# Attention slots reordered: Wo centred on the chip, output layer norm and residual in one pass from PSUM

### Which function is being tuned?

```python
def layernorm(x):                       # no scale, no shift
    m, v = mean(x, -1), var(x, -1)
    return (x - m) / sqrt(v + 1e-5)

def attention(x):                       # 16 sequences x 2048 tokens x 1024, 16 heads of 64
    q, k, v = x @ Wq.T, x @ Wk.T, x @ Wv.T          # split in heads
    k = k / max(norm(k), 1e-12)
    k_bar = mean(k, -1)
    rho = (1 - sigmoid(W_lambda * k_bar + b_lambda)) * sigmoid(W_gamma * k_bar + b_gamma)
    S = 0
    for t in range(T):
        S = rho[t] * S + (1 - rho[t]) * outer(v[t], k[t])
        y[t] = q[t] @ S
    return y @ Wo.T

x = x + layernorm(attention(layernorm(x)))
x = x + layernorm(ffn(layernorm(x)))    # 1024 -> 4096 -> 1024, weights rounded to -1, 0, 1 by their
                                        # mean absolute value, activations rounded to 8 bits
```

### What was edited?

Wo is centred on the chip: the mean over the output columns is taken from each row of it, so that the projection's rows have mean zero and the layer norm needs no mean. VectorE reads the statistics from the PSUM tile `KO` and then writes `xres = KO * rstd + xres` in one instruction; ScalarE's copy of `KO` to `fo` and its normalising pass over `fo` are gone, and `fo` with them. The output projection of tile c moves from the middle of slot c+1 to the end of slot c; K of tile c+4 moves ahead of the transposes and the state, and waits for the pass that reads the projection before it. The gates of a pair of tiles are begun in the odd slot before. `pts` is laid out so that its broadcast reads 4 KB rows. The staging of the feed-forward weights has five buffers in place of four and the rounded ones four in place of two; every fourth tile is summed by VectorE in place of every second; GpSimd asks for the tiles that follow a slot's at the start of the next slot.

```diff
+        def centre_w(n):
+            col = absacc[:, n - 24:n - 23]
+            e.wait_ge(wst_in[n % 6], 16 * (n // 6 + 1))
+            step(e.tensor_reduce(col, stage_tile(n), AX.X, ALU.add))
+            L.settle()
+            L.done(e.tensor_scalar(col, col, -1.0 / D, None, ALU.mult), cen_ready)
...
+        def cast_centred(n):
+            e.wait_ge(cen_ready, n - 23)
+            L.done(e.activation(wsb[3][:, (n % 8) * D:(n % 8 + 1) * D], stage_tile(n), AF.Identity,
+                                bias=absacc[:, n - 24:n - 23]), wcast_s)
...
         def ln_out_a(c):
-            e.wait_ge(o_out, c + 1)
-            moments(fo, bns_o, mvo)
+            e.wait_ge(o_full, c + 1)
+            moments(KO, bns_o, mvo)
             L.done(e.tensor_scalar(smo[:, 0:1], mvo[:, 1:2], 1e-5, None, ALU.add), v_out)
 
         def ln_out_b(c):
             e.wait_ge(r_out, c + 1)
-            L.done(e.scalar_tensor_tensor(smo[:, 2:3], mvo[:, 0:1], -1.0, smo[:, 1:2],
-                                          ALU.mult, ALU.mult), nmr_out)
+            e.wait_ge(xres_in[c % 2], 16 * (c // 2 + 1))
+            L.done(e.scalar_tensor_tensor(xres[c % 2][:], KO[:], smo[:, 1:2], xres[c % 2][:],
+                                          ALU.mult, ALU.add), x2_ready)
...
# TensorE, one slot
             scores(c, 0)
-            if c:
-                o_proj(c - 1)
-            scores(c, 1)
             if i == 0 and p + 1 < NP:
                 gates(p + 1)
             if p + 1 < NP:
-                for k in range(2):
-                    qv_proj(p + 1, 4 * i + k)
-                    qn += 1
+                qv_proj(p + 1, 4 * i)
+                qn += 1
+            scores(c, 1)
+            if p + 1 < NP:
+                qv_proj(p + 1, 4 * i + 1)
+                qn += 1
+            if c + 4 < NTT:
+                k_proj(c + 4)
             if c + 6 < NTT:
                 in_transposes(c + 6)
                 tb += 1
             state_update(c)
-            if c + 4 < NTT:
-                k_proj(c + 4)
             y_out_(c)
             if p + 1 < NP:
                 for k in range(2, 4):
                     qv_proj(p + 1, 4 * i + k)
                     qn += 1
+            o_proj(c)
...
# VectorE, one slot (after)
+            if c >= 1:
+                ln_out_a(c - 1)
             if c < NTT:
                 decay_scores(c, 0)
+            if gating:
+                gate_om(p + 1)
+            if c >= 1:
+                ln_out_b(c - 1)
+            if c < NTT:
+                decay_scores(c, 1)
+            if gating:
+                gate_bias(p + 1)
...
             if c + 4 < NTT:
                 k_reduce(c + 4)
                 if i == 1:
                     gate_max(p + 2)
+            if c + 7 < NTT:
+                ln_in_a(c + 7)
+            if i == 1 and c + 4 < NTT:
+                gate_z(p + 2)
+            if c + 7 < NTT:
+                ln_in_b(c + 7)
+            for n in quant_at.get(c, [])[:2]:
+                quant_tile(n)
+            if i == 1 and c + 4 < NTT:
+                gate_lr(p + 2)
             for n in quant_at.get(c, [])[2:]:
                 quant_tile(n)
...
# ScalarE, one slot (after)
             if c < NTT and i == 0 and not last:
                 gate_end(p + 1)
             if c + 1 < NTT:
+                decay(c + 1, 0)
+            if c < NTT and not last:
+                unload_qv(p + 1, 4 * i)
+                unload_qv(p + 1, 4 * i + 1)
+            if c == 0:
+                for n in range(24, 32):
+                    cast_centred(n)
+            if c + 1 < NTT:
                 decay(c + 1, 1)
+            if c + 4 < NTT:
+                unload_k(c + 4)
...
+            weights(0, 2)
+            if c < NTT:
+                unload_y(c)
+                if not last:
+                    unload_qv(p + 1, 4 * i + 2)
+                if c + 1 < NTT:
+                    cast_state(c)
+                if not last:
+                    unload_qv(p + 1, 4 * i + 3)
+            if i == 1 and c + 4 < NTT:
+                gate_norm(p + 2)
             if c + 7 < NTT:
                 ln_in_c(c + 7)
+            weights(2, 3)
+            if i == 1 and c + 4 < NTT:
+                gate_log(p + 2)
+            weights(3, 9)
+            if i == 1 and c + 4 < NTT:
+                gate_rho(p + 2)
...
# GpSimd, one slot
-            for n in sums[:2]:
+            for n in sum_at.get(c - 1, []):
                 next_tile(n)
+            for n in quant_at.get(c - 1, []):
+                put_tile(n)
...
# SyncE, ahead of the slots
         load_x(5)
+        load_x(6)
         store_gates(0)
-        spread(0)
-        spread(1)
-        load_x(6)
+        spread_e(0)
+        spread_p(0)
+        spread_e(1)
+        spread_p(1)
+        load_w(24, 32)
         load_x(7)
-        load_w(24, 32)
```

More of the change, by code:

```diff
@@ L122, in build_program @@
     Sbf = sb1("Sbf", [128, D], BF16)
-    fo = sb1("fo", [128, D], F32)
     ksq = sb1("ksq", [128, D], F32)
-    wst = [sb1("wst%d" % i, [128, 1024], F32) for i in range(4)]
+    wst = [sb1("wst%d" % i, [128, 1024], F32) for i in range(5)]
     wmk = sb1("wmk", [128, 1024], BF16)
-    wqo = [sb1("wqo%d" % i, [128, 1024], F8) for i in range(2)]
+    wqo = [sb1("wqo%d" % i, [128, 1024], F8) for i in range(4)]
     absacc = sb1("absacc", [128, 64], F32)
@@ L144, in build_program @@
     bns_o = sb1("bns_o", [128, 12], F32)
-    mvi = sb1("mvi", [128, 2], F32)
+    mvi_both = sb1("mvi", [128, 4], F32)
+    mvi = [mvi_both[:, 0:2], mvi_both[:, 2:4]]
     mvo = sb1("mvo", [128, 2], F32)
@@ L190, in build_program @@
     wst_in = [sem("wst_in%d" % i) for i in range(6)]
-    fw_in = [sem("fw_in%d" % i) for i in range(4)]
-    wqo_st = [sem("wqo_st%d" % i) for i in range(2)]
+    fw_in = [sem("fw_in%d" % i) for i in range(5)]
+    wqo_st = [sem("wqo_st%d" % i) for i in range(4)]
     x_in = [sem("x_in%d" % i) for i in range(2)]
@@ L296, in build_program, with summed_by_vector @@
     quant_at = {c: list(range(4 * (c - 14), 4 * (c - 13))) for c in range(14, 30)}
+    def summed_by_vector(n):
+        return n % 4 == 0
     def carried(c):
@@ L307, in vw_at @@
         return 7 + c + min(c, NTT - 6)
-    stage = wst + [Eb[2][:, 0:1024], Eb[2][:, 1024:2048]]
+    stage = wst + [Eb[2]]
     def stage_tile(n):
@@ L337, in load_w @@
                 if n >= 6:
-                    if n % 2 == 0:
+                    if n - 6 >= 24:
+                        q.wait_ge(wcast_s, 12 + n - 6 - 23)
+                    elif n % 2 == 0:
                         q.wait_ge(wcast_v, (n - 6) // 2 + 1)
@@ L347, in store_gates, with spread_e @@
             q.dma_start(lt_d[p].rearrange("(r t) -> r t", t=CH), ltp[:, 0:CH]).then_inc(ltp_st, 16)
-            q.dma_start(pt_d[p], ltp[:, CH:2 * CH]).then_inc(ltp_st, 16)
-            q.wait_ge(ltp_st, 32 * (p + 1))
-        def spread(c):
+            for i in range(2):
+                q.dma_start(pt_d[p, i].rearrange("hp a t -> a hp t"),
+                            ltp[i * 16:(i + 1) * 16, CH:2 * CH]).then_inc(ltp_st, 16)
+            q.wait_ge(ltp_st, 48 * (p + 1))
+        def spread_e(c):
             p, i = c // 2, c % 2
@@ L357, in spread, with spread_p @@
                         .broadcast_to([128, 16 * CH])).then_inc(e_in[c % 3], 16)
+        def spread_p(c):
+            p, i = c // 2, c % 2
             if c >= 2:
@@ L361, in spread @@
             for hp in range(2):
-                rows = pt_d[p, i * 16:(i + 1) * 16, :].rearrange("(a two) t -> two a t", two=2)
-                q.dma_start(Pb[c % 2][hp * 64:(hp + 1) * 64, :].rearrange("p (a t) -> p a t", t=CH),
-                            rows[hp:hp + 1].broadcast_to([64, 8, CH])).then_inc(p_in[c % 2], 16)
+                rows = pt_d[p, i, hp].rearrange("a t -> (a t)").rearrange("(o n) -> o n", o=1)
+                q.dma_start(Pb[c % 2][hp * 64:(hp + 1) * 64, :],
+                            rows.broadcast_to([64, 8 * CH])).then_inc(p_in[c % 2], 16)
         load_x(0)
@@ L375, in sync_program @@
         load_x(5)
+        load_x(6)
         store_gates(0)
-        spread(0)
-        spread(1)
-        load_x(6)
+        spread_e(0)
[3 more added lines that the diff above has]
+        load_w(24, 32)
         load_x(7)
-        load_w(24, 32)
         load_x(8)
         for c in range(NTT + 1):
+            if 1 <= c and c + 8 < NTT:
+                load_x(c + 8)
             if c < NTT:
@@ L400, in sync_program @@
                             ).then_inc(x2_st[(c - 1) % 2], 16)
+            if c + 2 < NTT:
+                spread_p(c + 2)
             if c == NTT - 1:
@@ L404, in sync_program @@
                 q.wait_ge(qv_full, 8 * NP)
-                for i in range(2):
-                    q.wait_ge(wqo_st[i], 32 * 16)
+                for i in range(4):
+                    q.wait_ge(wqo_st[i], 16 * 16)
                 for j in range(4):
@@ L465, in next_tile @@
         def next_tile(n):
-            if n % 2:
```

(117 more changed lines are left out.)

99 lines of the change are left out of this document (34 added, 65 removed).

### Where does the old version spend its time?

The page is one execution under the profiler, slowest core; times in us unless marked ns, Lnnn a source line. Parts: engine busy times, 40 slices in busy tenths (PEclk is TensorE's granted clock), DMA queues, the critical chain, the costliest instruction groups (busy, mean ns, idle before and its releaser), DMA issues.

```text
span 2090.4 us, 33652 instructions; the slowest of 8 cores (2076.8 to 2090.4 us)
## 1 busy us (share of the span) xinstructions
PE 1712.2 (82%) x11058; PEld 931.8 (45%) x11058; DVE 1407.8 (67%) x2286; ACT 1075.1 (51%) x1842; POOL 266.6 (13%) x393
## 2 busy tenths in 40 slices
PE   0426888888877777886079999999999999999997
PEld 0224555555544444553034444444444444444443
DVE  3314777777677767775058777777787787787784
ACT  2325666666667767774044444544544544544542
POOL 0001222222222222221000000000000000000000
PEclk9868898888888888997589999999999999999998
DMA  7156777777566666773920110110110110100100
GB/s 238 66 141 193 222 231 225 231 224 226 173 209 205 201 211 181 218 230 121 195 65 21 41 41 21 41 41 21 41 41 21 41 35 27 41 31 31 41 11 31
DMA packets 98874, 241.91 MB, mean 116 GB/s; under 512 B 8720, under 2 KB 50832, under 8 KB 94224
## 3 DMA queue, kind: packets, MB, share of 16 engines
q1 hardware_dynamic: 76480, 160.58, 25.2%
q0 software_dynamic: 22224, 79.18, 13.0%
HBM read 200.93 MB, written 42.47 MB: 116 GB/s over the span
## 4 chain that ended last, share of the span: by engine, by line
PE 60%; DVE 14%; ACT 10%; issue 8%; DMA 6%; DVEq 1%; POOL 1%; SPq 0%; ACTq 0%; POOLq 0%
PE F L745 21%; PE F1a L728 11%; PE F1b L728 11%; PE KO L654 6%; ACT s_wst L1175 2%; DMA s_b1x<-b 2%; PE TPa L711 2%; PE TPb L711 2%; DMA s_xin<-x 2%; PE KO L556 1%; PE F1a L732 1%; PE F1b L732 1%; ACT s_ksq L1155 1%; PE QBa L571 1%; DVE s_Ab L876 1%
## 5 line engine op out<-in xcount | busy, mean ns | idle before, releaser
L745 PE MATMUL F<-s_w2r,s_qhfm 128*128 128x512 fp8e4 x2048 | 464.6, 381 | 0.5 <-ACT s_qhfm L1314 0.5
L745 PEld LDWEIGHTS F<-s_w2r,s_qhfm 128*128 128x128 bf16 x2048 | 195.4, 98 | 214.3 <-issue 3.2
L728 PE MATMUL F1a<-s_w1r,s_qxfm 128*128 128x512 fp8e4 x1024 | 246.1, 384 | 5.0 <-ACT s_qxfm L1314 5.0
L728 PE MATMUL F1b<-s_w1r,s_qxfm 128*128 128x512 fp8e4 x1024 | 242.0, 379 | 0.0
L1324 ACT ACTIVATE s_gel<-F1a,s_c1col 128x1024 f16<-128x1024 f32 x64 | 71.0, 1110 | 197.9 <-PE F1a L732 197.9
L654 PE MATMUL KO<-s_wo,s_Yfm 128*128 128x512 bf16 x512 | 169.1, 504 | 3.7 <-ACT s_Yfm L1240 2.9
L1213 ACT ACTIVATE s_E<-s_E,s_ebias 128x128 f32<-128x128 f32 x512 | 156.2, 388 | 24.9 <-POOL s_E L462 24.7
L728 PEld LDWEIGHTS F1a<-s_w1r,s_qxfm 128*128 128x128 bf16 x1024 | 101.0, 99 | 128.9 <-issue 10.8
L728 PEld LDWEIGHTS F1b<-s_w1r,s_qxfm 128*128 128x128 bf16 x1024 | 98.8, 98 | 113.6
L1025 DVE TENSOR_REDUCE s_sm<-s_gel 128x1 f32<-128x4096 f16 x32 | 141.4, 4420 | 3.5
L1328 ACT ACTIVATE s_junk<-s_gel 128x1024 f16<-128x1024 f16 x128 | 135.3, 1057 | 11.7
(11 more groups left out here) (180 smaller groups left out, 3037.3 us busy)
## 6 DMA issues: line engine op xcount, KB each, us to landing
s_E<-lts SPq DMA_DIRECT2D x32, 1024.0 KB, 7.9
s_wst<-w1T POOLq DMA_DIRECT2D x64, 512.0 KB, 6.8
s_wst<-w2T POOLq DMA_DIRECT2D x64, 512.0 KB, 6.2
s_xin<-x SPq DMA_DIRECT2D x32, 512.0 KB, 6.8
s_Pb<-pts SPq DMA_DIRECT2D x64, 256.0 KB, 8.8
s_xres<-x SPq DMA_DIRECT2D x32, 512.0 KB, 4.5
x2s<-s_xres SPq DMA_DIRECT2D x32, 512.0 KB, 5.5
s_xq<-x2s SPq DMA_DIRECT2D x32, 512.0 KB, 4.1
```

Source lines behind the costliest of these rows:

```text
L728: i = e.matmul(F1[n % 2][:, half * 512:(half + 1) * 512], qxfm[c % 2][:, kc * 128:(kc + 1) * 128], w1r[:, lo:lo + 512], start=(kc == 0), s ...
L745: i = e.matmul(F2[:, eh * 512:(eh + 1) * 512], qhfm[:, kc * 128:(kc + 1) * 128], w2r[:, kc * D + eh * 512:kc * D + (eh + 1) * 512], start= ...
```

### What were the times without the change?

| | |
|---|---|
| time before, median of 3 runs | 2092.45 us (2089.63 to 2092.89) |
| the profiled execution's own time | 2092.01 us |
| its span, slowest core | 2090.4 us |
| spans of the 8 cores | 2076.8 to 2090.4 us |
| PE busy | 1712.2 us (82%) |
| DVE busy | 1407.8 us (67%) |
| ACT busy | 1075.1 us (51%) |
| POOL busy | 266.6 us (13%) |
| DMA moved | 241.91 MB in 98874 packets, 50832 of them under 2 KB |

### Faster or slower?

The edit saved 2.7% of the run time.

The changed kernel takes 2035.74 us (median of 4 runs, 2033.64 to 2038.81) against 2092.67 us for the one before, timed on the same chip: a ratio of 0.9732, with a 95% interval of 0.9715 to 0.9749. It is 57 us faster, and 107 were forecast. Runs in which the cores of one die show a lower granted clock are longer and are left out of the ratios, but for the longest of three (2017.47 us) behind the ratio of the kernel with one VectorE pass.

The account below looks back on a forecast made before the run. A hand-off ring through ACT's wait for the layer norm's scale was taken to bound the attention slots. Gains of 14 x 5.2 + 16 x 2.7 = 116 us, less 10 us, gave 1985 us, 8 in 10 between 1945 and 2035.

Parts of the forecast that it names:

- the same ring: Attention slots before the change: hand-offs bound the 26.7 us; ACT stops 5.69 us for the scale, TensorE 5.82 us behind it.
- A slot of the summing half: Attention slots that sum weight tiles: about 21.5 us each after the change, near PE's 18.5 warm plus waits; 14 x 5.2 us.
- the strongest way to slower: Two weight tiles before Yfm on ACT landing 8 us later: slots about 29 us, 2165 us total; slower given 0.08.
- its ring: Summing slot after the change: projection, statistics, scores, one pass freeing KO, K, its unload and sums, projection; about 21.5 us.
- DMA queues at 0.91: First stretch: DMA share rises from 0.73 to 0.91 as slots shorten, late tiles hold ACT before Yfm; 10 us taken off.
- A slot of the quantising half: Attention slots that quantise: VectorE's row, with waits for transposes and GpSimd, makes about 24 us; 16 x 2.7 us.
- VectorE gains nothing to do: Attention slots: VectorE does the copy's and normalising pass's work (1.0 and 1.24 us on ACT) within its residual pass.
- The start gains some 10 and loses about as much, the rest is untouched: Outside the slots: some 10 us gained by the earlier x tile, about as much lost centring Wo; nothing else changes.
- the forecast 116 us of the slots: Attention slots' total gain: 14 x 5.2 + 16 x 2.7 = 116 us, before 10 us is taken off.

### Why was the prediction right in direction and wrong in size?

**What bound the kernel before: right about the wait, wrong about what it was worth.** The forecast said that ScalarE stood 5.69 us in a slot for the layer norm's scale, that its copy of the attention output came late for it, and that TensorE stood 5.8 us behind that. ScalarE's wait was 4.6 us a slot on average over the 32. The change took ScalarE's copy and pass away, and that wait with them; VectorE's wait of 3.5 us a slot for K's unload on ScalarE, further round the same ring, fell to 0.4. But the slots in which the feed-forward weights are quantised became only 0.4 us shorter (26.8 us for 27.2), so there the ring was not the only bound: another of about the same length stood right behind it. The kernel as a whole became 57 us faster, from 2092.67 to 2035.74 us.

**A slot of the summing half, forecast at 21.5 us for 26.7: the step that failed most.** This is the half in which the feed-forward weights are summed. A slot took 24.9 us on the slowest core. The change lets GpSimd ask for all five weight tiles at the start of a slot, and lets ScalarE read two of them ahead of its copy of the attention output. In every second slot they were not there: ScalarE stood up to 6.7 us, and TensorE up to 7.9 us behind it. The forecast knew of this chain, named it as the strongest way to slower, and took off only 10 us for this and for fuller DMA queues together. With the requests sent as soon as each tile's buffer was free, and nothing else changed, the kernel took 0.9590 of the time before in place of 0.9732, 30 us less, and a slot 23.1 us; with the tiles requested as late as ever but read behind the copy, 0.9594 and 23.5 us. So this term, sized at 10 us, was 30 us of the total, 22 of them in the twelve summing slots measured. The forecast's 21.5 us were not reached even then. What its ring left out is the gates' chain, which runs from VectorE over ScalarE to VectorE in every second slot: with the requests spread, TensorE stood 2.9 us a slot for it (0.9 in the changed kernel), and the slots that hold it took 24 to 30 us where the others took 18.5 to 20.

**DMA queues at 0.91: wrong over the slots, right in a burst.** The forecast raised the DMA share from 0.73 to 0.91 in the summing half. Between 150 and 500 us it fell to 0.71, and rose only to 0.77 when the requests were spread and the slots became shorter, with no wait for a tile ahead of the copy. But in the 20 us behind a batch of five requests the engines were 89% busy, and the median of the five tiles took 16.4 us to land where 8 us is usual. It was the bunching, and not the amount. The Trainium skill, in "DMA: Bandwidth & Descriptors", section "Issuing engines are not separate DMA queues", says that transfers of all issuers run on the same 16 engines and interleave; the trace agrees, with GpSimd's five tiles at 42.8% and SyncE's transfers at 46.0% of the engines in that stretch.

**A slot of the quantising half, forecast at 24 us for 26.7: the right bound, sized too short.** It took 26.8 us, and 27.2 before. The forecast took VectorE's own row of work, in order, as the bound, with one wait for the transposes and one for GpSimd, and gave the sum without its parts. That the row bounds most of the slot was tested: with one of its two passes over each quantised tile left out, 3.2 us a slot, the stretch that holds fifteen of these slots became 36.6 us shorter of 48 possible, 24.5 us a slot. Three things lie between the 24 us and what was measured. VectorE's busy time rose from 19.6 to 21.4 us a slot, all of it because instructions ran beside GpSimd's mask: with the mask cut to one of 16 blocks it was 19.6 again. But the slots 14 to 28 became only 0.7 us shorter by it, and VectorE's wait for the transposes rose in its place. The gates' chain was left out: the slots that hold it took 28 to 29 us and the others 26 or less. And TensorE came out of a 7.5 us pause at the lower of its two clocks (granted clock 0.50, the 1.2 GHz level, for the next 3.7 us, and 1.00 some 2 us later), so that K took 4.2 us for 3.6 and VectorE stood 1.3 us for the transposes in the slot shown. That TensorE's order doesn't matter was tested too: with a Q and V block moved behind K the kernel took 0.9727 of the time before, for 0.9732, and the wait only moved.

**"VectorE gains nothing to do": wrong in one respect.** The statistics cost the same from PSUM as before from SBUF (0.70 us for 0.69), and the one pass that scales and adds took 1.28 us where the residual sum alone took 1.21. But the new order puts VectorE's Q scaling and quantising passes beside GpSimd's mask. What single instructions took over the median of their group, summed over the attention part, was 17 us before and 36 us after, 26 of these in the quantising slots. With the mask cut to one of 16 blocks it was under 1 us, the longest Q scaling fell from 3.33 to 1.34 us, and the kernel took 0.9614 of the time before, 25 us less than the changed kernel. Only 10.9 us of the 25 came in the quantising slots; 5.4 came in the summing ones and the rest at the two ends, and how much of it is the mask's own time on the way to the decays wasn't separated. The Trainium skill, in "SBUF — State Buffer", section "Who interferes with whom", says that a VectorE instruction with two SBUF inputs contends with a GpSimd instruction that reads SBUF, and that the ports they share are an exclusive lock. The trace agrees: 1.22 us became 3.30 beside a mask of 2.02, and the score multiplication, which reads one input from PSUM, never took over 0.69 us, though a mask ran beside it in four places. In six of the seven stretched scalings VectorE's instruction had begun 0.2 us before the mask and was still the one that took longer; GpSimd's times in the profile are rough, so this case doesn't settle which of the two waits.

**"The start gains some 10 and loses about as much, the rest is untouched": wrong, to the kernel's good.** The first slot began 24 us sooner, and the first slot itself, where Wo is now centred by eight VectorE sums, cost 8 us more. With the tile of x asked for late again the first slot began 10 us later and the kernel took 0.9764 of the time before, about 7 us more. Most of the other 14 us go with the first gates, which are stored at 93 us where it was 103 us, since one more unload of K no longer stands ahead of them; this was read in the traces and not tested alone. At the other end the feed-forward part began 14 us sooner after the last slot: the last residual pass ends a chain that now has no copy and no second pass and began at the slot's end, 14.8 us behind the last weighing of V where it had been 24.8; the other 4 lie in what follows it.

**The main cause of the measured outcome**, then: the wait on ScalarE is gone as forecast, but of the forecast 116 us of the slots only 24 arrived, since weight tiles asked for late and read ahead of the attention output took 30 us, 22 of them in the summing slots, and VectorE's full row took the gain of the quantising half. Some 30 us net came from the start and the end, which the forecast had put at nothing: of the 53 us by which the span fell, more than half came from where none was expected, and without that luck the forecast would have missed by more.

### What carries over to other kernels?

Taking work off an engine that waits gives at most the distance to the next full row: before a forecast, write down each engine's whole row of a slot in program order, with the pitch of its instructions and its waits, and not its busy time. When a side job (here the weight tiles) is read in program order ahead of something on the critical path, price its latest arrival in full: move it behind, or ask for it earlier. A chain that runs only in every second slot (here the gates) belongs in the forecast by itself, since the slots that hold it were 2 us longer and more. And look at the start and the end by themselves; with 32 slots and a long fill they can hold as much as the slots.

### What did the runs show of the hardware that was not expected?

- VectorE and GpSimd: beside a mask of 2.0 us over 128x2048 fp32, a two-input bf16 multiplication took 3.30 us for 1.22 and a fp32 to bf16 pass 2.31 for 0.69. With the mask small none of the former took over 1.34 us. The stretch costs the kernel only where it meets no other wait: 26 us of it lay in the quantising slots, and without it these became 10.9 us shorter.
- What TensorE's lower clock costs falls on whatever comes first behind a pause. The 16 matmuls of K took 3.6 us at a granted clock of 1.00, 4.24 us when a Q and V block stood between them and a 7.5 us pause, and 5.97 us when they came right behind a pause of 6.3 us and the scores (granted clock 0.57 over these 7 us). Reordering gave the time of one to the other and none to the kernel.
- Reading PSUM in place of SBUF cost the statistics 5 ns of 694. The residual pass, which now also scales, takes 1277 ns for 1213; it is another instruction, so the 64 ns are not the price of PSUM alone.
